# Reordering the weight prologue of a fused attention and FFN layer, with its FFN matrices rounded in fused operations

**Trace summary.** The page is one execution under the profiler, slowest core; times in us unless marked ns, Lnnn a source line. Parts: engine busy times, 40 slices in busy tenths (PEclk is TensorE's granted clock), DMA queues, the critical chain, the costliest instruction groups (busy, mean ns, idle before and its releaser), DMA issues.

```text
span 2128.1 us, 40102 instructions
## 1 busy us (share of the span) xinstructions
PE 2043.7 (96%) x14168; PEld 1923.4 (90%) x14168; DVE 1452.1 (68%) x3605; ACT 1365.7 (64%) x2757; POOL 1327.7 (62%) x1308
## 2 busy tenths in 40 slices
PE   4799999999999999999999999999999999999997
PEld 3699999999999999999989999999999999999986
DVE  7676667766677667766677666776667766776664
ACT  0566567666676657765577656776667765776653
POOL 3376558764686547765577654876568655676546
PEclk7899999999999999999999999999999999999998
DMA  2000000000000000000000000000000000000000
GB/s 80 12 17 14 21 23 29 22 22 12 22 27 25 22 8 26 25 26 19 22 26 26 12 22 22 26 26 22 12 22 26 26 22 9 26 26 22 12 12 24
DMA packets 59735, 47.80 MB, mean 22 GB/s; under 512 B 7633, under 2 KB 59282, under 8 KB 59538
## 3 DMA queue, kind: packets, MB, share of 16 engines
q1 hardware_dynamic: 59538, 45.25, 7.3%
HBM read 19.99 MB, written 16.78 MB: 17 GB/s over the span
## 4 chain that ended last, share of the span: by engine, by line
PE 80%; DVE 9%; ACT 5%; issue 3%; POOL 2%; DMA 0%; SPq 0%; ACTq 0%; POOLq 0%; DVEq 0%
PE psS L899 13%; PE psS L901 13%; PE psS L900 13%; PE psO L899 8%; PE psO L901 8%; PE psO L900 8%; PE psA L1039 3%; PE psA L1067 2%; PE psB L1039 2%; PE psC L899 2%; PE psC L900 1%; PE psC L901 1%; PE psS L1097 1%; ACT probs L580 1%; DVE pT_lo L760 1%
## 5 line engine op out<-in xcount | busy, mean ns | idle before, releaser
L580 ACT ACTIVATE probs<-psS,exp_bias 128x128 f32<-128x128 f32 (+15 forms) x128 | 149.7, 1170 | 368.9 <-DVE exp_bias L824 368.3
L899 PE MATMUL psS<-wgu_hi,xT_hi 128*128 128x352 f32 x1024 | 341.2, 333 | 4.9 <-ACT probs L580 4.2
L899 PE MATMUL psO<-v_hi,pT_hi 128*128 128x256 f32 x1088 | 323.3, 297 | 16.4 <-DVE pT_lo L760 16.4
L493 POOL TENSOR_TENSOR xv<-xv,xp 128x256 f32<-128x256 f32 x128 | 94.3, 736 | 382.1 <-DVE xp L777 382.1
L900 PE MATMUL psS<-wgu_lo,xT_hi 128*128 128x352 f32 x1024 | 330.3, 323 | 0.0
L901 PE MATMUL psS<-wgu_hi,xT_lo 128*128 128x352 f32 x1024 | 329.8, 322 | 0.0
L901 PE MATMUL psO<-v_hi,pT_lo 128*128 128x256 f32 x1088 | 307.3, 282 | 0.0
L900 PE MATMUL psO<-v_lo,pT_hi 128*128 128x256 f32 x1088 | 306.9, 282 | 0.0
L487 POOL TENSOR_TENSOR ffn<-ffn 128x704 f32<-128x704 f32 x128 | 217.8, 1701 | 126.5 <-DVE ffn L777 126.5
L465 POOL TENSOR_TENSOR ffn<-ffn,hinv 128x704 f32<-128x704 f32 x128 | 177.9, 1390 | 164.1 <-DVE hinv L881 161.6
L869 DVE TENSOR_TENSOR ffn<-ffn,psS 128x704 f32<-128x704 f32 x128 | 113.6, 888 | 201.5 <-PE psS L901 180.8
(11 more groups left out here) (159 smaller groups left out, 6211.7 us busy)
## 6 DMA issues: line engine op xcount, KB each, us to landing
y_in<-in_L_attn_y_all SPq DMA_DIRECT2D x32, 512.0 KB, 4.4
out<-x SPq DMA_DIRECT2D x128, 128.0 KB, 2.0
hT_x<-hT_hi SPq DMA_DIRECT2D x256, 32.0 KB, 1.8
nx<-in_L_ffn_w_down SPq DMA_DIRECT2D x1, 704.0 KB, 7.5
ffn<-in_L_ffn_w_gate SPq DMA_DIRECT2D x1, 640.0 KB, 5.1
ffn<-in_L_ffn_w_up SPq DMA_DIRECT2D x1, 640.0 KB, 6.3
probs<-in_L_attn_Wq SPq DMA_DIRECT2D x1, 256.0 KB
probs<-in_L_attn_Wk SPq DMA_DIRECT2D x1, 256.0 KB
```

The lines of the kernel that those rows point to most:

```text
L493: pool.tensor_tensor(xv[:, :], xv[:, :], xp[:, :].bitcast(F32), ALU.add).then_inc(x_quant, 1)
L580: act.activation(probs[:, t % 2, 0:(i + 1) * P], psS[:, 0:(i + 1) * P], ACT.Exp, bias=exp_bias[:, t % 2:t % 2 + 1], accum_out=row_sum[:, t ...
L899: pe.matmul(dst, a_hi, b_hi, start=first, stop=False)
```

**Starting point.**

| | before |
|---|---|
| median of three runs | 2130.74 us |
| the profiled execution's own time | 2129.84 us |
| span of the profile | 2128.1 us |
| TensorE matmul busy | 2043.7 us (96%) |
| VectorE busy | 1452.1 us (68%) |
| ScalarE busy | 1365.7 us (64%) |
| GpSimd busy | 1327.7 us (62%) |
| mean granted TensorE clock | 0.986 |

**Reference program.**

```python
def attn(y, Wq, bq, Wk, bk, Wv, bv, Wo, bo):          # y: 8 x 2048 x 256, f32
    q = (y @ Wq + bq) / sqrt(256); k = y @ Wk + bk; v = y @ Wv + bv
    w = softmax(where(causal, q @ k.T, -inf))
    return w @ v @ Wo + bo

def fp4_quant_dequant(x):                             # blocks of 16 along the last dim
    scale = max(max(|block|) / 6, 1e-12)
    return nearest_of([0, .5, 1, 1.5, 2, 3, 4, 6], |block / scale|) * sign(block) * scale

def fp4_linear(x, w):
    return einsum('bsk,nk->bsn', fp4_quant_dequant(x), fp4_quant_dequant(w))

x = layernorm(y + attn(y))
h = silu(fp4_linear(x, w_gate)) * fp4_linear(x, w_up) # w_gate, w_up: 704 x 256
out = layernorm(x + fp4_linear(h, w_down))            # w_down: 256 x 704
```

**Change tried.** The loads are put in another order (Wq and Wk, the first FFN matrix, Wv and Wo, y, the second matrix, the third), each group with a semaphore of its own, and the biases are loaded from ScalarE's queue. ScalarE takes over from VectorE the copies of the turned attention matrices, their high parts, the spread biases, and makes |w| times 2^22 for each FFN matrix. VectorE rounds an FFN matrix with two scalar_tensor_tensor operations, (max(|w| 2^22, 1.5 2^22) + w) and then max(...) minus that, where before it masked the exponent, scaled it, added and subtracted in four operations; the sign that this turns over is taken back by the scale. VectorE does this for all three matrices, and GpSimd's four passes are gone. TensorE does the Wq-Wk product and the Wv-Wo product apart, and turns the FFN matrices in banks psA, psB and psO (three in turn, before four banks of psS) as each matrix gets ready.

```diff
+        w_raw = raw_gu[:, 0:DW], raw_gu[:, DW:FW], raw_d
+        w_size = tuple(t[:, :, :].rearrange("p a n -> p (a n)")[:, 0:DW] for t in (hq, late, hq))
...
+        def ffn_bank(n):
+            return (psA, psB, psO)[n % 3]
...
+            sp.dma_start(blocks(raw_q, H), Wq.rearrange("(k p) n -> p k n", p=P)).then_inc(qk_loaded, 16)
+            sp.dma_start(blocks(raw_k, H), Wk.rearrange("(k p) n -> p k n", p=P)).then_inc(qk_loaded, 16)
+            sp.dma_start(gu[:, 0:full, :], wg[0:full * P, :].rearrange("(j p) n -> p j n", p=P)).then_inc(first_loaded, 16)
+            sp.dma_start(gu[0:rest, full, :], wg[full * P:INNER, :]).then_inc(first_loaded, 16)
+            sp.dma_start(gu[rest:P, full, :], wu[0:P - rest, :]).then_inc(first_loaded, 16)
+            sp.dma_start(blocks(raw_v, H), Wv.rearrange("(k p) n -> p k n", p=P)).then_inc(vo_loaded, 16)
+            sp.dma_start(blocks(raw_o, H), Wo.rearrange("(k p) n -> p k n", p=P)).then_inc(vo_loaded, 16)
+            load(0, 0)
             sp.dma_start(gu[:, full + 1:FFN_TILES, :],
-                         wu[P - rest:INNER, :].rearrange("(j p) n -> p j n", p=P)).then_inc(ffn_loaded, 16)
+                         wu[P - rest:INNER, :].rearrange("(j p) n -> p j n", p=P)).then_inc(second_loaded, 16)
             sp.dma_start(raw_d.rearrange("p (k n) -> p k n", n=INNER),
+                         wd.rearrange("(k p) n -> p k n", p=P)).then_inc(down_loaded, 16)
...
-            up, up_magic = raw_gu[:, DW:FW], w_magic[1]
-            pool.wait_ge(prep, PREP_SCALES)
-            pool.tensor_tensor(blocks(up), blocks(up), spread(winv[:, 1, :], DW // BLOCK), ALU.mult).then_inc(up_quant, 1)
-            pool.wait_ge(prep, PREP_SECOND_M)
-            pool.tensor_tensor(up, up, up_magic, ALU.add).then_inc(up_quant, 1)
-            pool.wait_ge(up_quant, 2)
-            pool.tensor_tensor(up, up, up_magic, ALU.subtract).then_inc(up_quant, 1)
-            pool.wait_ge(up_quant, 3)
-            pool.tensor_tensor(blocks(up), blocks(up), spread(wscale[:, 1, :], DW // BLOCK), ALU.mult).then_inc(up_quant, 1)
...
+            def spread_bias(spread_b, b):
+                for k in range(KH):
+                    act.activation(spread_b[:, k * P:(k + 1) * P], x2[:, 0, 0:P], ACT.Identity,
+                                   bias=b[:, k:k + 1]).then_inc(attn_w_act, 1)
+
+            def size_of_w(n):
+
+                act.wait_ge(w_quant[n], W_TIMES_INV)
+                act.activation(w_size[n].bitcast(F32R), w_raw[n], ACT.Abs, scale=SPREAD).then_inc(w_size_set[n], 1)
+
+            def copy_w(n):
+
+                bank, hi, _ = w_banks[n]
+                act.wait_ge(turned_ffn, n + 1)
                 act.activation(hi, bank, ACT.Copy).then_inc(w_hi_set, 1)
+
+            act.dma_start(raw_bq, bq.rearrange("(k p) -> p k", p=P), allow_slow_non_contiguous=True).then_inc(bias_loaded, 16)
+            act.dma_start(raw_bk, bk.rearrange("(k p) -> p k", p=P), allow_slow_non_contiguous=True).then_inc(bias_loaded, 16)
+            act.dma_start(raw_bv, bv.rearrange("(k p) -> p k", p=P), allow_slow_non_contiguous=True).then_inc(bias_loaded, 16)
+            act.dma_start(raw_bo, bo.rearrange("(a n) -> a n", a=1)).then_inc(bias_loaded, 16)
+            act.wait_ge(bias_loaded, 16 * 4)
+            act.activation(raw_bq, raw_bq, ACT.Copy, scale=QSCALE).then_inc(attn_w_act, 1)
+            act.wait_ge(turned_w, 1)
+            act.activation(raw_qT, psS[:, 0:KH * H], ACT.Copy, scale=QSCALE).then_inc(attn_w_act, 1)
+            act.activation(raw_kT, psS[:, ROWS:ROWS + KH * H], ACT.Copy).then_inc(attn_w_act, 1)
+            act.wait_ge(stored[0], 16)
+            spread_bias(raw_bkb, raw_bk)
+            act.wait_ge(made, 1)
+            act.activation(wqk_hi[:, :, :].rearrange("p k n -> p (k n)"), psS[:, 0:KH * H],
+                           ACT.Copy).then_inc(attn_w_act, 1)
+            size_of_w(FIRST)
+            act.wait_ge(turned_w, 2)
+            act.activation(raw_vT, psS[:, 2 * ROWS:2 * ROWS + KH * H], ACT.Copy).then_inc(attn_w_act, 1)
+            spread_bias(raw_bvb, raw_bv)
+            copy_work(0, *first_work[0])
+            act.wait_ge(made, 2)
+            act.activation(wvo_hi[:, :, 0:H], blocks(psS[:, ROWS:ROWS + KH * H], H), ACT.Copy).then_inc(attn_w_act, 1)
+            copy_work(0, *first_work[1])
+            size_of_w(SECOND)
+            act.wait_ge(attn_w, A_QBIAS)
+            copy_work(0, *first_work[2])
+            for n in range(FIRST_BANKS):
+                copy_w(n)
+            copy_work(0, *first_work[3])
+            size_of_w(DOWN)
+            for n in range(FIRST_BANKS, len(w_banks)):
+                copy_w(n)
...
-            def w_magics(w, n):
-
-                m = w_magic[n]
-                link(dve.tensor_scalar(m.bitcast(U32), w.bitcast(U32), EXPONENT, None, ALU.bitwise_and))
-                link(dve.tensor_scalar(m, m, MAGIC, MAGIC, ALU.mult, ALU.max))
...
-            def w_add(w, n):
-                link(dve.tensor_tensor(w, w, w_magic[n], ALU.add))
-
-            def w_subtract(w, n):
-                link(dve.tensor_tensor(w, w, w_magic[n], ALU.subtract))
-
-            def w_times_scale(w, n):
-                link(dve.tensor_tensor(blocks(w), blocks(w), spread(wscale[:, n, :], DW // BLOCK), ALU.mult))
-
...
+            def w_times_inv(n):
+
+                w = w_raw[n]
+                dve.tensor_reduce(wamax[:, n % 2, :], blocks(w), AX.X, ALU.max,
+                                  apply_absolute_value=True).then_inc(w_quant[n], 1)
+                sixth, clamp = (-SIXTH / NUDGE, ALU.min) if n == DOWN else (SIXTH / NUDGE, ALU.max)
+                dve.wait_ge(w_quant[n], W_MAX)
+                dve.tensor_scalar(wscale[:, n % 2, :], wamax[:, n % 2, :], sixth, 6e-12 * sixth,
+                                  ALU.mult, clamp).then_inc(w_quant[n], 1)
+                dve.tensor_scalar(wdiv[:, n % 2, :], wamax[:, n % 2, :], SIXTH * NUDGE, 1e-12 * NUDGE,
+                                  ALU.mult, ALU.max).then_inc(w_quant[n], 1)
+                dve.wait_ge(w_quant[n], W_DIV)
+                dve.reciprocal(winv[:, n % 2, :], wdiv[:, n % 2, :]).then_inc(w_quant[n], 1)
+                dve.wait_ge(w_quant[n], W_INV)
+                dve.tensor_tensor(blocks(w), blocks(w), spread(winv[:, n % 2, :], DW // BLOCK),
+                                  ALU.mult).then_inc(w_quant[n], 1)
+
+            def w_rounded(n):
+
+                w = w_raw[n]
+                dve.wait_ge(w_size_set[n], 1)
+                dve.scalar_tensor_tensor(out=w, in0=w_size[n], scalar=1.5 * SPREAD, in1=w, op0=ALU.max,
+                                         op1=ALU.add).then_inc(w_quant[n], 1)
+                dve.wait_ge(w_quant[n], W_ADDED)
+                dve.scalar_tensor_tensor(out=w, in0=w_size[n], scalar=1.5 * SPREAD, in1=w, op0=ALU.max,
+                                         op1=ALU.subtract).then_inc(w_quant[n], 1)
+                dve.wait_ge(w_quant[n], W_ROUNDED)
+                dve.tensor_tensor(blocks(w), blocks(w), spread(wscale[:, n % 2, :], DW // BLOCK),
+                                  ALU.mult).then_inc(w_quant[n], 1)
+
+            def w_rest(n):
+
+                bank, hi, lo = w_banks[n]
+                dve.wait_ge(w_hi_set, n + 1)
+                dve.tensor_tensor(lo, bank, hi.bitcast(F32), ALU.subtract).then_inc(w_lo_set, 1)
...
+            dve.wait_ge(first_loaded, 16 * 3)
+            w_times_inv(FIRST)
+            dve.wait_ge(made, 1)
+            dve.tensor_copy(qbias[:, :], psS[:, 3 * ROWS:3 * ROWS + KH]).then_inc(attn_w, 1)
+            dve.tensor_copy(shift_b[:, :], psS[:, 3 * ROWS + KH:3 * ROWS + KH + 1]).then_inc(attn_w, 1)
+            dve.wait_ge(attn_w_act, B_QK_HI)
+            dve.tensor_tensor(wqk_lo[:, :, :].rearrange("p k n -> p (k n)"), psS[:, 0:KH * H],
+                              wqk_hi[:, :, :].rearrange("p k n -> p (k n)").bitcast(F32),
+                              ALU.subtract).then_inc(attn_w, 1)
+            column = blocks(psS[:, 3 * ROWS + KH + 1:3 * ROWS + 2 * KH + 1], 1)
+            dve.tensor_copy(wvo_hi[:, :, H:H + 1], column).then_inc(attn_w, 1)
+            dve.wait_ge(attn_w, A_COLUMN_HI)
+            dve.tensor_tensor(wvo_lo[:, :, H:H + 1], column, wvo_hi[:, :, H:H + 1].bitcast(F32),
+                              ALU.subtract).then_inc(attn_w, 1)
+            w_rounded(FIRST)
+            dve.wait_ge(second_loaded, 16)
+            w_times_inv(SECOND)
             rest_of_work(0, *first_work[0])
-            w_add(first, 0)
-            w_subtract(first, 0)
+            dve.wait_ge(attn_w_act, B_VO_HI)
+            dve.tensor_tensor(wvo_lo[:, :, 0:H], blocks(psS[:, ROWS:ROWS + KH * H], H),
+                              wvo_hi[:, :, 0:H].bitcast(F32), ALU.subtract).then_inc(attn_w, 1)
+            dve.wait_ge(made, 2)
+            dve.tensor_copy(vbias[:, :], psS[:, 2 * ROWS:2 * ROWS + H]).then_inc(attn_w, 1)
             rest_of_work(0, *first_work[1])
```

(199 more changed lines are left out.)

17 lines of the change are left out of this document (removed).

**Estimate beforehand.** The prediction took the loop as bound by TensorE and untouched; VectorE's start 7.5, work 39.2 and waits 5 us put the loop's start at 51.7 us, 12.3 us earlier, giving 2118.5 us, between 2113.5 and 2124.5 us.

**Outcome.** Run time stayed within half a per cent, down by 0.42%.

| | before | after |
|---|---|---|
| median of four runs | 2130.52 us (2128.32 to 2131.81) | 2120.28 us (2117.47 to 2121.97) |
| ratio after / before | | 0.9958, 95% interval 0.9946 to 0.9970 |
| the profiled execution's own time | 2129.84 us | 2121.97 us |
| span of the profile | 2128.1 us | 2120.2 us |
| start of the loop (first product of Wv-Wo with y) | 64.01 us | 54.86 us |

The kernel is faster by 0.42% (0.30 to 0.54%), about 9 us; the two medians differ by 10.24 us. The last two lines of the table show where: the loop starts 9.15 us earlier and takes as long as it did, to 1.2 us. (In the eight profiles of this study the loop takes 2062.3 to 2065.3 us, without order in it, and repeated runs of one kernel differ by up to 4.5 us. The loop's start is therefore the sharper measure, and the experiments are read by it.

The account below looks back on a forecast made before the run.

Parts of the forecast that it names:

- That the time would move as the loop's start moves: Loop behind the prologue: untouched, so the time moves as much as its first product, 12.3 us earlier, to about 2118.4 us.
- That VectorE would start earlier, at 7.5 us: Prologue: VectorE waits for the first FFN matrix, not all weights, and starts at 7.5 us by bytes instead of 15.43 us.
- That VectorE would wait 5 us: Prologue: 5 us of VectorE waits, for the Wq-Wk product (about half of 8.88 us) and once or twice for ScalarE's absolute values.
- That the work would be 39.2 us: VectorE in the prologue: 27.7 us for three matrices, 6.2 us for ten rests, 5.3 us for attention and y rests and copies.
- That the end of the overlap with GpSimd would help: VectorE's prologue passes over 128 x 1408: 1.62 us each alone, where one took 4.45 us beside GpSimd.
- That ScalarE in the middle of the path might eat the gain: Prologue, no-gain case: ScalarE, behind late bias loads, holds VectorE 12 us more; time about 2131 us; within 0.2%: 0.05.

**Why the prediction was right, and which of its terms were not.**

**The main cause.** The loop is bound by TensorE and starts when VectorE has made the rest of the last FFN bank; the change lets VectorE get there 9.15 us earlier (54.86 us instead of 64.01 us), and the run is shorter by about that (2120.28 us instead of 2130.52 us, ratio 0.9958, 0.9946 to 0.9970). It does so mainly because VectorE has less to do: its busy time from its first FFN operation to the loop fell from 44.89 to 37.35 us. The largest single piece is the fused rounding, which saves two operations of 0.89 us for each of three matrices: with the old rounding put back alone the loop started 4.38 us later, at 59.24 us, and the ratio to before was 0.9985 (0.9975 to 0.9994) in place of 0.9958. With the late start (VectorE waits for all FFN weights) and the two copies of the attention products' high parts put back as well, it started 6.84 us later, at 61.70 us.

**That the time would move as the loop's start moves: right.** From the loop's first product to the end of the span it is 2064.1 us before and 2065.3 us after.

**That VectorE would start earlier, at 7.5 us (an estimate by bytes, with no row beside it), and that this counts: the step that was wrong, though the total hid it.** VectorE started at 9.08 us, 6.35 us earlier than before. But when it was made to wait for all FFN weights again, and started at 15.71 us, the loop moved by only 1.58 us. The earlier start was spent on waiting for TensorE's product of Wq and Wk.

**That VectorE would wait 5 us: the term that was mis-sized.** Its idle time in the stretch was 8.4 us (45.78 minus 37.35), and 4.59 us of that one wait, for that product. The forecast took the product as half of a block of TensorE work that had lasted 8.88 us in the profile before, 4.4 us; it took 7.85 us. Two things were missed. The product has 28 passes (records of an fp32 product, two for each), among them all twenty of one column, and not half of the block's 32; the same 28 passes had taken about 6.2 us before, added up from their records. And a part of them had been fast then: passes of 256 columns started 0.43 us apart until 19.7 us and 0.22 us from there on, those of one column 0.21 and 0.11 us; in the kernel after all 28 went at the slow spacing, that of the lower level of TensorE's clock. At the fast one they would have taken about 4.1 us, an estimate from these spacings. The start, at 10.17 us, was held as well, because ScalarE's copies ahead of it waited for the bias loads until 8.36 us. With the first matrix's rounding moved into that wait, and nothing else changed, the loop started 4.85 us earlier, at 50.01 us, and the ratio to before was 0.9951 (0.9934 to 0.9967). So the wait was on the path and not only beside it. Of the 4.85 us, 0.35 us are an earlier first load, which that edit does not explain.

**That the work would be 39.2 us: near.** The busy time was 37.35 us; records of successive operations overlap by up to 0.1 us, which a sum of durations counts twice. Start, work and wait were forecast as 7.5 + 39.2 + 5 = 51.7 us and came out as 9.08 + 37.35 + 8.43 = 54.86 us. The work was 1.9 us less than forecast and the start and the wait 1.6 and 3.4 us more, so the total is off by 3.2 us and part of its closeness is luck.

**That the end of the overlap with GpSimd would help: little.** Beside GpSimd VectorE's add took 2.71 us, its subtract 4.45 us and its scaling 3.29 us, and 1.62 us each without it. But the same kernel with only GpSimd's four passes moved to VectorE began its loop 1.01 us earlier and ran in the same time (ratio 0.9997, 0.9988 to 1.0006): the passes that VectorE takes over cost what the other passes get back. The Trainium skill (SBUF — State Buffer, Who interferes with whom) says that a VectorE instruction with two SBUF inputs contends with a GpSimd instruction that reads SBUF; the trace agrees, 4.45 us against 1.62 us for a subtraction of that kind. The Trainium skill (Perfetto Trace Analysis, Optimizing Scalar/DVE Operations) says that moving work between these two engines might not help for this reason; the runs agree, 63.00 us against 64.01 us for the loop's start.

**That ScalarE in the middle of the path might eat the gain: no.** VectorE's waits for ScalarE were 0.2 to 0.9 us each, 3.3 us together. Yet work taken off VectorE gained nothing where VectorE waited anyway: with the two high parts copied by VectorE again, 0.68 us each, the loop started at 54.57 us, no later than the 54.86 us without it.

**What stays open.** Between the kernel with the late start, the old rounding and the two copies put back (loop at 61.70 us) and the kernel before without GpSimd's passes (63.00 us) lie 1.30 us. The other ScalarE copies, the order of the banks and the finer waits were not tried one by one. Nor was the late start tried together with the earlier rounding, where an early load should count for more. No run makes TensorE's passes fast ahead of the Wq-Wk product, so what that would give the loop's start is not shown.

**What to carry to other kernels.**

When one engine works through a prologue in order, add up its operations, but draw the waits too: a load moved forward gains little if the next operation in the fixed order needs something slower (here 6.6 us of earlier load gave 1.6 us). Price an fp32 product on TensorE by its passes and not by its columns alone, and by the spacing that the records show for the stretch in which it will run (here 0.43 or 0.22 us for the same pass), and look for work that is ready to be placed in a long wait before taking more work away. Judge a change of a prologue by the start of the loop, which here showed differences of 1 us, where whole runs of 2120 us differ by up to 4.5 us among themselves.

**What the runs showed of the hardware that was not expected.**

A product with one column is not nearly free: twenty fp32 passes of one column and eight of 256 columns, each with 128 x 128 weights, took 7.85 us. A pass of one column took half as long as one of 256 columns, 0.21 and 0.43 us.

The same passes had two speeds, 0.43 and 0.22 us for 256 columns and 0.21 and 0.11 us for one, and the clock that the profile's views print does not tell them apart here: it reads 1.00 in both. The trace holds no clock before 19.7 us (kernel before) and 25.1 us (kernel after), where it begins with 1.00; the views print 1.00 for the time ahead of that too. The lengths say that this was the lower of the clock's two levels, 1.2 and not 2.4 GHz: four transposes of 128 x 128 f32 took 1.06 us from 18.75 us on, where 1.00 is printed, and 1.06 us from 30.73 us on, where the granted clock on record is 0.50. In both kernels the passes become fast where the record begins.

A scalar_tensor_tensor with two f32 operands of 128 x 1408 took 1.62 us, as long as a plain tensor_tensor, so its second operation was free; a tensor_scalar of that size took 0.89 us. Folding two operations into one was worth the tensor_scalars that it made needless, and ScalarE's 1.37 us for the absolute values were hidden but for 0.3 and 0.6 us.
